# The up products of the expert stages as three float32r products on split weights, and 71 tiles in place of 72

## The edit

The up weights are split once, on GpSimd at the start of the kernel, into a part rounded to float32r and the float32r remainder, and both are written to a DRAM tensor, from which ScalarE's queue loads 512 KB for a tile in place of 256 KB. ScalarE's copy of the turned rows rounds them to float32r, and VectorE, as a new operation at the end of its step, takes the remainder. Each float32 up product becomes three float32r products that accumulate in the same place. The stage runs 71 tiles: the last round is shortened from 12 tiles to 11, on every engine.

```diff
+TILES_RUN = TOKENS * TOPK // XROWS + NE - 1
 ROUNDS = XTILES // STEP
+FINAL = TILES_RUN - (ROUNDS - 1) * STEP
...
+        up_dram = dram("up_dram", [P, NE, 2, 2 * HID])
...
-        tile_up = [sb(f"tile_up{i}", [P, 2 * HID]) for i in range(WSLOTS)]
+        tile_ups = sb("tile_ups", [P, WSLOTS, 2, 2 * HID], F32R)
+        tile_up = [tile_ups[:, i, :, :] for i in range(WSLOTS)]
...
-        xt = pair2("xt", [P, XROWS], F32)
+        xt = pair2("xt", [P, 2, XROWS], F32R)
...
-        expo = sb("expo", [P, 4, SEQ])
+        with nc.sbuf_tensor("expo", [P, 4, SEQ], F32) as expo:
+            pass
+        up_parts = sb("up_parts", [P, 2, NE * HID], F32R)
...
+            lo, hi = up_parts[:, 0, :], up_parts[:, 1, :]
+            raw = lo.bitcast(F32)
+            for half in range(2):
+                if half:
+                    pool.wait_ge(up_stored, 2 * 16)
+                pool.dma_start(raw, w_up[:, half * (NE * HID):(half + 1) * (NE * HID)]).then_inc(up_in, 16)
+                pool.wait_ge(up_in, 16 * (half + 1))
+                nc.gpsimd.tensor_copy(hi, raw).then_inc(split_up, 1)
+                pool.wait_ge(split_up, 2 * half + 1)
+                nc.gpsimd.tensor_tensor(lo, raw, hi.bitcast(F32), ALU.subtract).then_inc(split_up, 1)
+                pool.wait_ge(split_up, 2 * half + 2)
+                of = slice(half * (NE // 2), (half + 1) * (NE // 2))
+                for part, src in enumerate((hi, lo)):
+                    pool.dma_start(up_dram[:, of, part, :], src.bitcast(F32).rearrange("p (e n) -> p e n", n=2 * HID)).then_inc(up_stored, 16)
...
-                    nc.scalar.activation(xt[i % 2][:], ps_xt[i % 2], ACT.Copy).then_inc(xt_ready, 1)
+                    nc.scalar.activation(xt[i % 2][:, 0, :], ps_xt[i % 2], ACT.Copy).then_inc(xt_ready, 1)
...
-                    nc.scalar.dma_start(tile_up[i % WSLOTS][:], w_up[:, bass.ds(e * (2 * HID), 2 * HID)]).then_inc(tile_up_in[i % WSLOTS], 16)
+                    nc.scalar.dma_start(tile_up[i % WSLOTS].bitcast(F32), up_dram[:, bass.ds(e, 1), :, :].rearrange("p e k n -> p (e k) n")).then_inc(tile_up_in[i % WSLOTS], 16)
...
-                    pe.wait_ge(xt_ready, done(f, t))
+                    pe.wait_ge(xlo_ready, done(f, t))
...
                     for h in range(2 * HCH):
-                        last = nc.tensor.matmul(ps_up[i % 2][:, h, :], tile_up[i % WSLOTS][:, h * P:(h + 1) * P], xt[i % 2][:],
-                                                start=True, stop=True)
+                        hi, lo = (tile_up[i % WSLOTS][:, part, h * P:(h + 1) * P] for part in range(2))
+                        nc.tensor.matmul(ps_up[i % 2][:, h, :], hi, xt[i % 2][:, 0, :], start=True, stop=False)
+                        nc.tensor.matmul(ps_up[i % 2][:, h, :], hi, xt[i % 2][:, 1, :], start=False, stop=False)
+                        last = nc.tensor.matmul(ps_up[i % 2][:, h, :], lo, xt[i % 2][:, 0, :], start=False, stop=True)
                     last.then_inc(up_ready, 1)
...
+                def split_x(n, i):
+
+                    dve.wait_ge(xt_ready, done(f, n * STEP + i))
+                    nc.vector.tensor_tensor(xt[i % 2][:, 1, :], ps_xt[i % 2], xt[i % 2][:, 0, :].bitcast(F32),
+                                            ALU.subtract).then_inc(xlo_ready, 1)
...
-                    for i in range(STEP):
+                    for i in range(min(STEP, left)):
                         if i + 2 < left:
                             gate(n, i + 2)
                         add_bias(n, i, e[i])
...
                             take_bias(i + 4, e[i + 4])
+                            split_x(n, i + 4)
...
-                steps(LAST, STEP)
+                steps(LAST, FINAL)
```

More of the change, by code:

```diff
@@ L294, in program @@
         xtile_in = [sem(f"xtile_in{i}") for i in range(SLOTS)]
-        xt_ready, bias_ready = sem("xt_ready"), sem("bias_ready")
+        xt_ready, xlo_ready, bias_ready = sem("xt_ready"), sem("xlo_ready"), sem("bias_ready")
+        up_in, split_up, up_stored = sem("up_in"), sem("split_up"), sem("up_stored")
         tile_up_in = [sem(f"tile_up_in{i}") for i in range(WSLOTS)]
@@ L342, in done, with uses @@
         def done(f, t):
-            return t + (1 + f * XTILES)
+            return t + (1 + f * TILES_RUN)
+        def uses(slots, at):
+            return -(-(TILES_RUN - at % slots) // slots)
         def loaded(f, n, slots, at):
-            return n * (16 * (STEP // slots)) + 16 * (f * (XTILES // slots) + at // slots + 1)
+            return n * (16 * (STEP // slots)) + 16 * (f * uses(slots, at) + at // slots + 1)
         def stored_before(f, n, at):
-            return n * (16 * XPARTS * (STEP // SLOTS)) + 16 * (XPARTS * (f * (XTILES // SLOTS) + at // SLOTS) + 1)
+            return n * (16 * XPARTS * (STEP // SLOTS)) + 16 * (XPARTS * (f * uses(SLOTS, at) + at // SLOTS) + 1)
         FIRST_USED = [(k_sb[:], consts), (wqkv_sb[:], w_qkv)]
@@ L413, in experts @@
                         reload(n, i)
-                for i in range(STEP - SLOTS):
+                for i in range(FINAL - SLOTS):
                     reload(LAST, i)
                 for i in range(SLOTS):
-                    sp.wait_ge(y_stored[i], 16 * (XPARTS * (XTILES // SLOTS) * (f + 1) + 1))
+                    sp.wait_ge(y_stored[i], 16 * (XPARTS * uses(SLOTS, i) * (f + 1) + 1))
                 if f == FIRST:
@@ L518, in experts, with step @@
             def experts(f):
-                with pool.Fori(0, ROUNDS) as n:
-                    for i in range(STEP):
[L522 to L527, removed]
+                def step(n, i):
+                    pool.wait_ge(ytile_ready, done(f, n * STEP + i) + YTILE_FIRST)
+                    pool.sem_inc(place_taken, 1)
+                    for h in range(XPARTS):
+                        nc.gpsimd.indirect_dma_start(
+                            result_dram, bass.IndirectOffsetOnAxis(ap=result_row[i % SLOTS][:, h:h + 1], axis=0),
+                            ytile[i % SLOTS][:, h, :], None, bounds_check=NO_RESULT - 1, oob_is_err=False).then_inc(y_stored[i % SLOTS], 16)
+                with pool.Fori(0, LAST) as n:
+                    for i in range(STEP):
+                        step(n, i)
+                for i in range(FINAL):
+                    step(LAST, i)
             pool.wait_ge(split_done, 1)
@@ L718, in experts @@
                 act.wait_ge(table_ready, f + 1)
+                act.wait_ge(up_stored, 4 * 16)
                 e = read(mybir.EngineType.Activation, tile_expert[0:1, 0:2 + WSLOTS], NE - 1)
@@ L1284, in experts @@
                     place_rows(0, t)
+                split_x(0, 0)
+                split_x(0, 1)
                 for t in range(2):
                     gate(0, t)
+                    split_x(0, t + 2)
                 with dve.Fori(0, LAST) as n:
                     steps(n, 2 * STEP)
-                steps(LAST, STEP)
+                steps(LAST, FINAL)
             def invert_norms(m):
```

## The computation

```python
def _L0_ffn_ref(x, Wr, br, Wl1, bl1, Wl2, bl2, biases_N):
    D, H, N, K = (128, 256, 8, 2)
    scores_BSN = jnp.einsum('bsd,nd->bsn', x, Wr) + br
    w_BSN = jax.nn.softmax(scores_BSN, axis=-1)
    _, idx_BSK = jax.lax.top_k(scores_BSN + biases_N[None, None, :], K)
    ...
    h_NM2H = jnp.einsum('md,ndh->nmh', x_MD, Wl1) + bl1[:, None, :]
    a_NMH, b_NMH = (h_NM2H[..., :H], h_NM2H[..., H:])
    y_NMD = jnp.einsum('nmh,nhd->nmd', jax.nn.silu(a_NMH) * b_NMH, Wl2) + bl2[:, None, :]
    ...
    y_MD = jnp.einsum('mn,nmd->md', ew_MN, y_NMD)

x = x + attention(layernorm(x))
x = x + _L0_ffn_ref(layernorm(x), ...)
x = x + recurrent_mixing(layernorm(x))
x = x + _L0_ffn_ref(layernorm(x), ...)
```

## Where the time went without the edit

| | |
|---|---|
| time, median of 3 runs | 1198.04 us (1195.47 to 1198.8) |
| the profiled execution's own time | 1196.83 us |
| span of the profiled execution | 1194.6 us |
| mean granted TensorE clock | 0.812 of full speed |
| busy: PE, DVE, POOL, ACT | 849.1, 799.7, 619.1, 574.1 us |
| chain that ended last, by engine | PE 47%, DVE 28%, issue 7%, ACT 6%, POOL 5%, DMA 5% |
| chain, costliest lines | up products 21%, down products 10% |

### One profiled run, no edit

How to read it: one execution, slowest core, us unless ns; L and a number is a source line. 1 busy time by engine, 2 the same in 40 slices (tenths; PEclk the granted TensorE clock), 3 DMA queues, 4 the chain that set the end, 5 groups by cost and what they waited for, 6 DMA issues and landing times.

```text
span 1194.6 us, 19403 instructions
## 1 busy us (share of the span) xinstructions
PE 849.1 (71%) x4498; PEld 671.5 (56%) x4499; DVE 799.7 (67%) x2662; ACT 574.1 (48%) x1630; POOL 619.1 (52%) x594
## 2 busy tenths in 40 slices
PE   3697787756179999992675667667632699999930
PEld 2476666655169999992242334233311599999930
DVE  4589888875525555552699999999885255555547
ACT  2767766651033434342775657576521233433325
POOL 2005554564526676665117556655563267666640
PEclk9778877875579999996788686867765799999975
DMA  6013222221446666652221223121118366666539
GB/s 180 18 54 89 89 84 85 70 76 60 116 122 193 179 189 182 185 155 77 68 71 53 75 88 101 53 71 38 51 57 231 110 181 187 185 184 185 175 105 326
DMA packets 160921, 143.34 MB, mean 120 GB/s; under 512 B 17731, under 2 KB 133580, under 8 KB 160752
## 3 DMA queue, kind: packets, MB, share of 16 engines
q1 hardware_dynamic: 122288, 71.25, 21.5%
q10 hardware_dynamic: 20736, 37.76, 10.3%
q0 software_dynamic: 17856, 33.88, 8.5%
HBM read 94.27 MB, written 50.63 MB: 121 GB/s over the span
## 4 chain that ended last, share of the span: by engine, by line
PE 47%; DVE 28%; issue 7%; ACT 6%; POOL 5%; DMA 5%; SPq 0%; DVEq 0%; POOLq 0%; ACTq 0%
PE banks L958 21%; PE banks L978 10%; POOL queue_dram L514 4%; DVE rope_c L1423 4%; DVE stats L1115 3%; PE banks L841 3%; PE banks L966 3%; PE banks L855 2%; PE banks L895 2%; PE banks L867 2%; DMA out<-xmid 2%; DVE top L1380 1%; PE banks L874 1%; DVE den L1329 1%; DVE den L1402 1%
## 5 line engine op out<-in xcount | busy, mean ns | idle before, releaser
L514 POOL DMA_INDIRECT queue_dram<-hffn,place_i x256 | 286.1, 1117 | 312.5 <-DVE place_i L1197 215.5
L525 POOL DMA_INDIRECT result_dram<-ytile,result_row x288 | 283.1, 983 | 159.1 <-issue 102.9
L958 PE MATMUL banks<-xt,tile_up 128*128 128x256 f32 x1152 | 277.4, 385 | 0.5 <-DVE gated L1256 0.5
L1256 DVE SCALAR_TENSOR_TENSOR gated<-banks,tile_bias,gated 128x256 f32<-128x256 f32 x288 | 126.1, 479 | 201.9 <-ACT gated L694 200.6
L694 ACT ACTIVATE gated<-banks,tile_bias 128x256 f32<-128x256 f32 x288 | 120.7, 470 | 241.8 <-PE banks L958 222.6
L958 PEld LDWEIGHTS banks<-xt,tile_up 128*128 128x128 f32 x1152 | 211.8, 194 | 23.8 <-DVE gated L1256 1.0
L978 PE MATMUL banks<-wdown_sb,gated 128*128 x1152 | 152.1, 276 | 1.3 <-DVE ytile L1264 1.3
L978 PEld LDWEIGHTS banks<-wdown_sb,gated 128*128 128x128 f32 x1152 | 140.2, 192 | 1.9 <-issue 1.6
L966 PE MATMUL banks<-k_sb,xtile 128*128 128x128 f32 x288 | 56.7, 280 | 58.2 <-DMA xtile<-queue_dram 58.2
L841 PE MATMUL banks<-k_sb,hmix 128*128 128x128 f32 x128 | 28.0, 360 | 81.1 <-ACT hmix L601 52.1
L966 PEld LDWEIGHTS banks<-k_sb,xtile 128*128 128x128 f32 x288 | 41.1, 144 | 73.4 <-issue 57.9
(11 more groups left out here) (195 smaller groups left out, 1630.7 us busy)
## 6 DMA issues: line engine op xcount, KB each, us to landing
tile_up<-w_up ACTq DMA_DIRECT2D x144, 256.0 KB
xtile<-queue_dram SPq DMA_DIRECT2D x144, 130.0 KB, 2.2
qkv<-result_dram SPq DMA_DIRECT2D x24, 512.0 KB, 4.1
x_dram<-xres SPq DMA_DIRECT2D x32, 256.0 KB, 2.5
result_dram<-ytile,result_row POOLq DMA_INDIRECT x288
xin<-x SPq DMA_DIRECT2D x16, 256.0 KB, 5.1
xold<-x SPq DMA_DIRECT2D x16, 256.0 KB, 4.6
queue_dram<-hffn,place_i POOLq DMA_INDIRECT x256, 2.3
```

The source lines that it names most:

```text
L514: nc.gpsimd.indirect_dma_start(queue_dram, bass.IndirectOffsetOnAxis(ap=place_i[s][:, at:at + 1], axis=0), hffn[s][c][:, j, :], None).then ...
L525: nc.gpsimd.indirect_dma_start(result_dram, bass.IndirectOffsetOnAxis(ap=result_row[i % SLOTS][:, h:h + 1], axis=0), ytile[i % SLOTS][:, h ...
L958: last = nc.tensor.matmul(ps_up[i % 2][:, h, :], tile_up[i % WSLOTS][:, h * P:(h + 1) * P], xt[i % 2][:], start=True, stop=True)
L1256: last = nc.vector.scalar_tensor_tensor(gated[i % GSLOTS][:, h, :], ps_up[i % 2][:, HCH + h, :], tile_bias[i % STEP][:, HCH + h:HCH + h + ...
```

## Forecast, written ahead of the run

The prediction took GpSimd's row stores, 1.29 us apart, to bound the expert stages, with transfers as near. 38 us saved less about 6 gave 32 us, so 1166 us, range 1152 to 1192 us.

## Measured

Faster: a run takes 1.8% less time than it did.

The changed kernel takes 1173.29 us (median of 9 runs, 1169.51 to 1183.12) against 1196.85 us before (10 runs): a ratio of 0.9815, 95% interval 0.979 to 0.984. That is 23.6 us less. The profiled execution lies a little above all nine, at 1183.8 us with a span of 1181.9 us, 12.7 us under the span before; part of what follows explains why it is so far up.

What follows compares the result with a forecast made beforehand.

Steps and rivals of the forecast that it cites:

- A float32r product (float32r is the type to which the change rounds) streams its columns once, in a quarter of a float32 product's time: TensorE in the expert stages: one pass over 256 columns, 0.107 us; up products 1.29 us, a tile 2.41 us.
- The way to a slower kernel: TensorE's up products: two passes each, 0.215 us, a tile 3.7 us, kernel about 1315 us; slower given 0.12.
- GpSimd sets the new floor: Both expert stages: row stores 1.29 us apart, 141 gaps, 181.9 us; 19.2 us less in each stage.
- The 72nd tile is worth one tile's time in each stage: Expert stages: 71 tiles counted, so 141 gaps between GpSimd's stores; no separate size given for the dropped tile.
- A few us of each stage are lost to the transfers: Expert stages: weights' transfers double, about 2.6 us a tile, losing a few us of the gain in each.
- The split at the start is over before it matters, but for 1 to 2 us of transfers: Kernel start: GpSimd's split should end before its first scatter; its transfers may cost 1 to 2 us.
- VectorE's subtraction fits in its idle time: Expert stages: VectorE's extra subtraction fits in its idle half; no cost given.
- 38 us from the stages: Both expert stages: 19.2 us less in each at GpSimd's store pace, 38 us in all.
- about 6 us for the transfers and the start: Expert stages and kernel start: about 6 us taken off the 38 us, leaving 32 us.

## Review

### Why the prediction was right, and which of its steps missed

The kernel became faster by 23.6 us, mainly because each expert stage became 14.8 us shorter: 201.0 us before and 186.2 us after, from its first to its last store. About 12 us of that come from the float32r products, which take TensorE 1.40 us a tile in place of 1.72 us, and the rest from running 71 tiles in place of 72. The prediction had 1166 us; 1173.3 us lies inside its range of 1152 to 1192 us.

- **A float32r product (float32r is the type to which the change rounds) streams its columns once, in a quarter of a float32 product's time.** Right in the main, and a little too short: 0.107 us was taken, 0.117 us measured (twelve in 1.40 us). A tile takes TensorE 2.53 us, not 2.41 us, and 2.84 us before. The way to a slower kernel, two passes over the columns at 0.215 us a product, did not happen.
- **GpSimd sets the new floor.** Right, and the main step. Its stores can follow each other every 1.285 us, so 141 gaps take 181.2 us. With one product in place of three, TensorE was idle 26% of the time in the first stage, which still took 181.9 us: GpSimd, not TensorE, holds it there. The second stage took 184.3 us, with two gaps of 2.4 us at the starts of rounds. In the changed kernel itself TensorE, with 2.53 us a tile against 2.57 us, is only 2% faster, so a stage can gain little by a faster TensorE or a faster GpSimd alone.
- **The 72nd tile is worth one tile's time in each stage.** Right: with the 72nd tile dropped and float32 products kept, the stages were 2.8 and 1.9 us shorter and the kernel 4.5 us faster (ratio 0.9962, interval 0.9948 to 0.9975). The rest of the two stages' 29.6 us comes with the products.
- **A few us of each stage are lost to the transfers.** The size was right, but for the larger part the cause was another. A stage lies 5.0 us above GpSimd's pace. With the fetched weights halved, and the transfers' busy share down from 0.93 to 0.70, only 1.1 to 1.8 us came back, no more than the stage varies from kernel to kernel. At the start of each round of 12 tiles, ScalarE reads 12 entries of the table that names each tile's expert, in 2.6 to 2.9 us, and starts no silu meanwhile. With one entry read for each tile in place of 12 in one go, 3.9 and 2.4 us came back with the same 512 KB a tile. The read took as long before the change, but there it was hidden: TensorE's turns (its transposes of each tile's rows) came every 2.84 us right across it, and GpSimd, whose stores at that place lay 2.5 to 2.7 us apart, made up for it within six tiles, at 2.57 us a tile against 2.84 us. After the change the turn that follows the read comes 3.1 to 3.7 us after the one before it, and with two engines at 2.53 and 2.57 us nothing makes up for that. A busy share near one was read as a limit; it was close to one, but rows and weights are fetched six and four tiles ahead.
- **The split at the start is over before it matters, but for 1 to 2 us of transfers.** This step failed. The split did end long before GpSimd's first scatter, at about 55 us of 102. But while GpSimd rounded and subtracted, VectorE's products and scalings stood still: in the profiled execution two products took 5.59 us in place of 1.29 us, and eight scalings 8.00 us in place of 2.11 us. VectorE is on the path to that scatter, which came 10.9 us late. With the arithmetic left out and all its transfers kept, the scatter came at 89.5 us, earlier than the 91.5 us before the change, so no cost of the transfers shows. It is a matter of meeting: of four profiled executions with the arithmetic, three had the scalings meet the second half of the split and their first scatter at 102.2 to 102.5 us; in one the scalings ran before it, and the scatter came at 92.7 us. A late start fits the profiled execution's 1183.8 us against the median of 1173.3 us; how many of the other executions met it is not known. In the median the loss is about 4 us, by the kernel without the arithmetic (1169.4 us); the intervals of the two just overlap, so that size is not firm.
- **VectorE's subtraction fits in its idle time.** Right in steady state, but not while the second stage filled in the profiled execution: there the first subtraction stood behind the placing of the first three tiles' rows, and the third tile's rows landed late.

```profile
939.79 0.22 DVE L1280 SCALAR_TENSOR_TENSOR result_row<-xtile,expert_all 128x2 int32<-128x2 f32 x1 [2.59 <-DMA xtile<-queue_dram]
939.93 0.75 DVE L1298 TENSOR_TENSOR xt<-banks,xt 128x256 fp32r<-128x256 f32 x2
940.40 0.58 PE L992 MATMUL banks<-xt,tile_ups 128*128 128x256 f32 x1 [2.72 <-DVE xt L1298]
```

TensorE's first float32r product, on the second stage's first tile, waits 2.72 us for VectorE, which waited 2.59 us for rows of a tile that is needed only later. From TensorE's first turn to the first store this stage took 17.3 us, 14.6 us before. That is one execution: with the split's arithmetic left out, with half the weights fetched and with the table read tile by tile, all in the same order on VectorE, the same stretch took 15.1, 15.3 and 14.1 us. Another order was not tried.

The forecast of 32 us was 38 us from the stages less about 6 us for the transfers and the start; 23.6 us were measured. The stages gave 29.6 us, so more than 8 us of the 38 us were lost there alone. Of the 6 us between 29.6 and 23.6 us the split's arithmetic accounts for about 4 us, by the medians; the other 2 us were not traced.

On the failed step the Trainium skill bears. "SBUF — State Buffer", section "Who interferes with whom", says that VectorE and GpSimd share a pair of ports to SBUF, the on-chip memory, under an exclusive lock, held for a whole instruction, that a VectorE operation with two SBUF inputs contends for it with a GpSimd operation that reads SBUF, and that scalings and copies can do so in a two-port mode. The traces agree: both kinds stood still here (5.59 us for 1.29 us, 8.00 us for 2.11 us) until a subtraction of 5.35 or 4.49 us had ended.

### What to carry to other kernels

When the engine that sets the pace becomes faster, look at once for the engine next behind it, by the smallest distance between its operations where nothing holds them; here it was 1.285 us a store, and 141 of them, 181.2 us, are within 3% of the 186.2 us that a stage took. Then look for whatever happens once a round and was hidden so far, such as a read of a table into registers. Work that is moved to an idle GpSimd is not free when VectorE is on the path at that time, and a loss that depends on which operations meet shows as a wider spread of the times, not only as a later median.

### What the runs showed of the hardware

- A float32r product of 128 x 128 weights with 256 columns took 0.117 us at full granted clock where a float32 product took 0.43 us; three take 0.82 of the time of one.
- GpSimd's subtraction of 128 x 2048 elements took 4.5 to 5.4 us and its rounding copy 1.9 us, and VectorE's products and scalings stood still for most of that; one scaling of 128 x 128 elements, which took 0.34 us otherwise, took 4.65 us.
- Transfers at a busy share of 0.93, 295 GB/s, did not set the pace of a stage: at a share of 0.70 it was only 1.1 to 1.8 us shorter, of 186.2 us.
- ScalarE's read of 12 table entries into registers took 2.6 to 2.9 us; read one by one, an entry took 0.29 us (median of 132), so the sum is no smaller, but spread over the tiles most of it is hidden.
